# Mixer stacks sent from SBUF to SBUF, maxima masked in VectorE, x turned batch by batch, and a new order

### Which function is being tuned?

```python
x = _layernorm(x + _L0_attn_ref(x, ...), axis=-1)       # a: gated attention, 8 heads, decays by gates i and f
x = _layernorm(x + _L0_xattn_ref(x, ctx, ctx, mask, ...), axis=-1)   # b: masked attention, 16 heads of 8
x = _layernorm(x + _L0_ffn_ref(x, phi, W, b), axis=-1)  # c: MoE with soft dispatch
...
# a, in a scan over the tokens, for each head
m_new = jnp.maximum(f_t + m, i_t)
C = exp(f_t + m - m_new) * C + exp(i_t - m_new) * (k_t * v_t)
h_t = (q_t * scale) @ C / (jnp.maximum(jnp.abs(qn), jnp.exp(-m_new)) + 1e-06)
# b
score = jnp.einsum('bhqd,bhkd->bhqk', q, kk) / jnp.sqrt(HD)
score = jnp.where(mask == 0, -jnp.inf, score)
weights = jax.nn.softmax(score, axis=-1)
out = einsum('bhqk,bhkd->bhqd', weights, v) ... @ wo.T + bo
```

### Which lines change?

- The stacks are sent straight from SBUF to SBUF, part by part, into 64 rows per half, in which unused rows are zeroed beforehand; the DRAM tensors are gone.
- From the third batch on (`MASKED_BY_PE = 2`) TensorE adds no mask to the scores of the maxima; VectorE runs `tensor_tensor_reduce` (add the mask, keep the maximum) for each head instead of one reduction for two heads.
- x is turned for the MoE after each batch (`b.turn_x`), not at the MoE's start.
- The gate projections go by two halves of the output rows. The store of the gates' maxima and their first load move to ScalarE's queue, the first batch's causal additions to VectorE, most of the opening's clearing to later, and the masks behind the gates.
- `STARTS`, `PACE` and a new `FIRST` place all steps anew.

```diff
-
-                    flat = L[:].rearrange("p r b n -> p (r b n)")
-                    for n in range(4):
-                        act.wait_ge(xt_full, n + 1)
-                        act.activation(xT[:, 2 * n:2 * n + 2, :],
-                                       flat[:, 512 * n:512 * n + 512].rearrange("p (b m) -> p b m", b=2),
-                                       ACT.Copy).then_inc(xt_done, 1)
...
-                    flat = L[:].rearrange("p r b n -> p (r b n)")
-                    for n in range(4):
-                        for k in range(4):
-                            mm = pe.transpose(flat[:, 512 * n + P * k:512 * n + P * k + P],
-                                              x_all[:, 4 * n + k, :], ident[:, :])
-                        mm.then_inc(xt_full, 1)
-                    pe.wait_ge(xt_done, 4)
-                    pe.wait_ge(minus_done, 1)
                     def logits(u):
...
         pe.wait_ge(self.w_in, 16)
-        for b in range(B):
-            if b % 2 == 0:
-                pe.wait_ge(xT_in[b // 2], 16)
+        for i in range(B // 2):
+            for b in (i, i + B // 2):
+                if i % 2 == 0:
+                    pe.wait_ge(xT_in[b // 2], 16)
             for k in range(2):
-                mm = pe.matmul(G[:, k, :], self.wg[:, k, b, :], xT[:, b, :], start=b == 0, stop=b == B - 1)
+                for b in (i, i + B // 2):
+                    rows = slice(32 * (2 * b // B), 32 * (2 * b // B) + 32)
+                    mm = pe.matmul(G[rows, k, :], self.wg[:, k, b, rows], xT[:, b, :], start=i == 0,
+                                   stop=i == B // 2 - 1, skip_group_check=True)
...
         act.wait_ge(self.pre_done, 2)
         act.activation(self.gate[:], self.pre[:], ACT.Tanh).then_inc(self.tanh_done, 1)
+        act.wait_ge(self.g_done, 1)
+        act.dma_start(self.g_dram, self.g[:, :]).then_inc(self.stored, 16)
         act.wait_ge(self.m_done, 1)
         act.activation(self.em[:, :], self.m[:, :], ACT.Exp, scale=-1.0).then_inc(self.em_done, 1)
...
         dve.tensor_tensor(self.m[:, :], self.g[:, :], self.F[:, :], ALU.add).then_inc(self.m_done, 1)
-    def store(self, sp):
-        sp.wait_ge(self.g_done, 1)
-        sp.dma_start(self.g_dram, self.g[:, :]).then_inc(self.stored, 16)
-
     def turn(self, pe, banks, ident):
...
+PAIRED = {"q": (0, 0, 0, 1, 1, 2), "k": (0, 1, 2, 0, 1, 0)}
+ONES_ROW = 6
+PAIRED_IN = 16 * 6
+
+
+def spread_part(eng, parts, dst, which, part, full, slots=range(HD)):
+
+    for slot, c in enumerate(PAIRED[which]):
+        if c == part and slot in slots:
+            eng.dma_start(dst[slot:P:HD].rearrange("p h n -> p (h n)"), parts[:, part, :]).then_inc(full, 16)
+
...
+
 STARTS = {
-    "g.masks0": 0, "g.project0": 133.3, "g.scan0": 360.2, "a.qk0": 371.6, "a.split0": 409, "a.split1": 423.8,
...
+    "b.key2": 1836.8, "b.values1": 1849.0, "b.key3": 1912.0, "b.values2": 1933.1, "b.residual0": 2133.9,
+    "b.mrow0": 1936.4, "b.values3": 1974.9, "b.by_token0": 2020.2, "b.turn_out0": 2101.7, "b.output0": 2161.4,
+    "b.apply0": 2321.5, "b.turn_x0": 2346.5,
 }
-PACE = {"a": (0, 218.7, 386.1, 573.4, 787.9, 969.9, 1368.7, 1760.2),
-        "b": (0, 240.1, 473.2, 706.7, 946.2, 1237.7, 1478.2, 1716.8), "g": (0,)}
+MASKED_BY_PE = 2
+
+FIRST = {
+    "a.qk0": -291.0, "a.split0": -155.6, "a.split1": 49.1, "a.split2": 52.5, "a.send0": 8.7, "a.send1": 271.4, "a.send2": 604.6,
+}
...
     def __init__(self, banks, pairs):
-        placed = sorted((start + PACE[op[0]][b], at, op, n, b)
+        placed = sorted((FIRST.get(f"{op}{n}", start) if b == 0 else start + PACE[op[0]][b], at, op, n, b)
                         for at, ((op, n), start) in enumerate(zip(MIXER_PLAN, STARTS.values()))
...
+        masked = sc.sb("masked", [P, 4, 2, S], BF16)
...
                 sp.dma_start(gates.wg[:], w["a_wg"]).then_inc(gates.w_in, 16)
-                for n in range(1, B // 2):
+                for n in (2, 1, 3):
                     load_xT(n)
                 for dst, src in weights:
...
                 def maxima_of_gates(b, n):
+                    if b == 0:
+                        return
+                    if b == 1:
+                        sp.wait_ge(g_in[0], 16)
                     sp.wait_ge(gates.stored, 16)
                     if b >= NW:
                         wait_bank_free(sp, "a.outputs", b - NW)
                     g = gates.g_dram[rows_of(b), :].unsqueeze(0)
                     sp.dma_start(W[b % NW][:, :, 0:S], g.broadcast_to([P, NH, S])).then_inc(g_in[b % NW], 16)
-                def store_a(b, n):
-                    sp.wait_ge(a_parts_done, b + 1)
-                    for i in range(4):
-                        slots = slice(1, 5) if i < 2 else slice(0, 4)
-                        sp.dma_start(a_dram[b % 2][i, slots].rearrange("c p n -> p c n"),
-                                     aparts[R * i:R * i + R, slots]).then_inc(a_stored, 16)
-
-                def load_a(b, n):
-
-                    sp.wait_ge(a_stored, 64 * (b + 1))
-                    need(sp, p_done, 4 * (b - 1))
-                    settle(sp, spare)
-                    for half in range(2):
-                        for dst, t, slots in ((aq, 0, ((1, 0), (2, 1))), (ak, 1, ((1, 1), (0, 1)))):
-                            stack_rows(sp, dst[b % 2], half, a_dram[b % 2][2 * t + half]
-                                       .rearrange("c (d h) n -> c d (h n)", d=DQ), slots, a_stack_in[b % 2])
-
-                def store_b(b, n):
-                    sp.wait_ge(b_parts_done, b + 1)
-                    sp.wait_ge(b_again, b + 1)
-                    for half in range(2):
-                        sp.dma_start(b_dram[b % NB][half].rearrange("c p n -> p c n"),
-                                     bparts[HALF * half:HALF * half + HALF]).then_inc(b_stored, 16)
-
-                def load_b(b, n):
-
-                    sp.wait_ge(b_stored, 32 * (b + 1))
-                    if b >= NB:
-                        wait_pair_free(sp, "b.key3", b - NB, ".1")
-                    settle(sp, spare)
-                    for half in range(2):
-                        parts = b_dram[b % NB][half].rearrange("c (d h) n -> c d (h n)", d=HD)
-                        for dst, slots in ((bq, ((0, 0), (1, 1))), (bk, ((5, 1), (4, 1)))):
-                            stack_rows(sp, dst[b % NB], half, parts, slots, b_stack_in[b % NB])
+                def send_a(b, n):
+
+                    if n == 0:
+                        if b < 2:
+                            sp.wait_ge(zeroed, 4)
+                        need(sp, p_done, 4 * (b - 1))
+                        settle(sp, spare)
+                    sp.wait_ge((a_first, a_middle, a_parts_done)[n], b + 1)
+                    for which, dst, rows in (("q", aq, slice(0, HALF)), ("k", ak, slice(HALF, P))):
+                        spread_part(sp, aparts[rows], dst[b % 2], which, n, a_stack_in[b % 2])
+
+                def send_b(b, n):
+
+                    if n == 0:
+                        if b < NB:
+                            sp.wait_ge(zeroed, 5 + 2 * NB)
+                        else:
+                            wait_pair_free(sp, "b.key3", b - NB, ".1")
+                        settle(sp, spare)
+                        sp.dma_start(bq[b % NB][ONES_ROW:P:HD].rearrange("p h n -> p (h n)"), none[:, :])\
+                            .then_inc(b_stack_in[b % NB], 16)
+                    sp.wait_ge((b_first, b_middle, b_parts_done)[n], (2, 1, 1)[n] * (b + 1))
+                    for t, which, dst in ((0, "q", bq), (1, "k", bk)):
+                        spread_part(sp, bparts[:, t], dst[b % NB], which, n, b_stack_in[b % NB])
                 def max_rows(b, n):
...
+                def clear(b, n):
+
+                    for i, t in enumerate((aV, *bV)):
+                        pool.memset(t[:], 0.0).then_inc(cleared, 1)
+                        pool.wait_ge(cleared, i + 1)
+                        ones = t[:, :, :, :, DV:DV + 1] if i == 0 else t[:, :, :, HD:HD + 1]
+                        pool.memset(ones, 1.0).then_inc(ones_set, 1)
+                    for t in (none, *bq, *bk):
+                        pool.memset(t[:], 0.0).then_inc(zeroed, 1)
                 def split_a(b, n):
...
                         pool.tensor_copy(bs[:, b % 2], gates.bT[:, :, rows_of(b)]).then_inc(bs_done, 1)
+                    if b == 0:
+                        return
+                    if n == 0:
...
                     src, done = take(act, "a.qk", b)
                     need(act, a_parts_done, b)
-                    need(act, a_stored, 64 * b)
+                    if b:
+                        act.wait_ge(a_stack_in[(b - 1) % 2], A_SENT * ((b - 1) // 2 + 1))
                     settle(act, spare)
                     act.activation(az[:, :], src[:, 0:S], ACT.Copy)
-                    act.activation(aparts[:, 0:2, :], src[:, 0:S].unsqueeze(1).broadcast_to([P, 2, S]),
-                                   ACT.Copy).then_inc(done, 1)
```

(142 more changed lines are left out.)

45 lines of the change are left out of this document (17 added, 28 removed), and 21 rows, old and new, of the table STARTS.

### What does the profiler show before the change?

One profiled execution on the slowest core, in us unless ns is written; L12 is line 12 of the kernel. 1 busy time (PEld: TensorE's weight loads), 2 busy tenths in 40 slices (PEclk: granted clock), 3 DMA queues, 4 the chain that ended last, 5 costly groups with the idle time before them and its releaser, 6 DMA issues. The chain is left out here.

```text
span 542.6 us, 9624 instructions; the slowest of 8 cores (537.2 to 542.6 us)
## 1 busy us (share of the span) xinstructions
PE 435.5 (80%) x3544; PEld 248.6 (46%) x3544; DVE 344.6 (64%) x715; ACT 243.2 (45%) x478; POOL 203.0 (37%) x240
## 2 busy tenths in 40 slices
PE   4405557587979999999999959989998967888885
PEld 2203324333424434443334449878876842354343
DVE  0303886799876678686665226999899536942913
ACT  0115665636557758766446723443443310431061
POOL 3136667742360452221110114998888610001001
PEclk9855686759989999999999968999999979898899
DMA  7386442646524231312300028011112101011000
GB/s 166 101 225 205 140 127 68 175 115 212 150 48 131 65 91 29 91 41 60 96 5 2 1 58 229 19 40 55 44 40 60 31 21 48 2 31 30 1 1 10
DMA packets 40470, 41.59 MB, mean 77 GB/s; under 512 B 4444, under 2 KB 33870, under 8 KB 40040
## 3 DMA queue, kind: packets, MB, share of 16 engines
q1 hardware_dynamic: 38328, 38.13, 25.6%
q10 hardware_dynamic: 2096, 2.85, 1.6%
HBM read 32.82 MB, written 6.49 MB: 72 GB/s over the span
## 5 line engine op out<-in xcount | busy, mean ns | idle before, releaser
L1159 DVE TENSOR_REDUCE m_mx<-m_ring 128x2 f32<-128x512 f32 x128 | 81.9, 684 | 32.1 <-PE m_ring L1310 30.8
L1054 ACT ACTIVATE m_E<-m_Sc 128x1024 f32<-128x1024 f32 x64 | 62.0, 1022 | 35.4 <-PE m_Sc L1338 35.2
L435 PE MATMUL c_L<-held_c_phi,c_xT 128*128 128x128 f32 x512 | 64.6, 282 | 0.7 <-ACT c_xT L311 0.7
L435 PEld LDWEIGHTS c_L<-held_c_phi,c_xT 128*128 128x128 f32 x512 | 63.3, 198 | 3.5 <-ACT c_xT L311 1.1
L332 ACT ACTIVATE c_E<-c_L 128x1024 f32<-128x1024 f32 x32 | 32.8, 1023 | 52.6 <-PE c_L L444 50.6
L369 DVE TENSOR_REDUCE c_M<-c_L 128x128 bf16<-128x1024 f32 x32 | 38.7, 1208 | 17.4 <-PE c_L L435 17.4
L999 ACT ACTIVATE m_W<-m_W,m_bs 128x128 f32<-128x128 f32 (+1 forms) x128 | 46.1, 445 | 2.6 <-POOL m_W L917 2.6
L293 POOL TENSOR_TENSOR c_half_sum<-c_E 128x512 f32<-128x512 f32 x32 | 40.7, 1272 | 17.4 <-ACT c_E L332 15.7
L917 POOL TENSOR_TENSOR m_W<-m_W,m_future 128x1024 f32<-128x1024 f32 x16 | 37.4, 2357 | 8.4 <-DMA m_W<-gates_g_dram 8.4
L1310 PE MATMUL m_ring<-m_maskq,held_identb 128*128 128x512 bf16 x128 | 40.5, 399 | 0.0
L1338 PE MATMUL m_Sc<-m_maskk,held_identb 128*128 128x512 bf16 x128 | 38.8, 385 | 0.0
(11 more groups left out here) (297 smaller groups left out, 815.9 us busy)
## 6 DMA issues: line engine op xcount, KB each, us to landing
m_W<-gates_g_dram SPq DMA_DIRECT2D x8, 1024.0 KB, 8.5
m_b_parts<-m_bparts SPq DMA_DIRECT2D x16, 256.0 KB, 3.6
c_We<-in_c_W SPq DMA_DIRECT2D x16, 256.0 KB, 2.9
m_bq<-m_b_parts SPq DMA_DIRECT2D x32, 96.0 KB
m_bk<-m_b_parts SPq DMA_DIRECT2D x32, 96.0 KB
m_a_parts<-m_aparts SPq DMA_DIRECT2D x32, 64.0 KB, 1.9
m_aq<-m_a_parts SPq DMA_DIRECT2D x32, 48.0 KB
m_ak<-m_a_parts SPq DMA_DIRECT2D x32, 48.0 KB
```

Of the source, the lines that this page charges most:

```text
L435: mm = pe.matmul(L[:, u % RING, b, :], xT[:, b, tt * P:(tt + 1) * P], phi[:, c * P:(c + 1) * P], start=b % 4 == 0, stop=True, skip_group_c ...
L1054: act.activation(E[:, (2 * g + kt) % 4, :, :], Sc[:, i, :].rearrange("p (j q) -> p j q", j=GJ), ACT.Exp, scale=SCALE).then_inc(pair_free[i ...
L1159: dve.tensor_reduce(mx[:, qt, col:col + 2], src.rearrange("p (c k) -> p c k", c=2), AX.X, ALU.max).then_inc(done, 1)
```

### How fast was the old version?

| what (slowest core) | value |
|---|---|
| span; granted TensorE clock, mean of the core | 542.6 us; 0.895 |
| busy in the span: TensorE, VectorE, ScalarE, GpSimd | 435.5, 344.6, 243.2, 203.0 us |
| 25 to 50 us: TensorE, VectorE busy; DMA share | 4.8, 3.7 us; 0.82 |
| 100 to 125 us: TensorE, VectorE busy; granted clock | 19.3, 20.8 us; 0.71 |
| 225 to 250 us: TensorE, VectorE busy; granted clock | 25.0, 18.5 us; 1.00 |
| 300 to 325 us: TensorE, VectorE busy; granted clock | 19.0, 6.5 us; 0.82 |
| reductions of the maxima on VectorE, whole span | 128 of 684 ns, 81.9 us |
| mask matmuls of the maxima, whole span | 128 of 399 ns, 40.5 us |

### What did the forecast say?

It saw an opening of waits with no engine full, then TensorE nearly full from 200 to 275 us with VectorE likely to fill: 546.3 - 7 (opening) - 5 (middle) - 3 (handover) = 531 us, range 518 to 544 us.

### What happened to the run time?

Run time went down by 3.1%.

The changed kernel takes 529.56 us (527.77 to 529.88), where the kernel before takes 546.19 us: the ratio is 0.969, with a 95% interval of 0.967 to 0.971. The profiled execution took 529.49 us, with a span of 527.7 us on its slowest core. The prediction of 531 us is 1.4 us off; two of its three terms were not the right size.

A forecast was written before the change was run, and what follows sets the result against it.

The forecast's parts named there:

- three terms: Savings forecast at the end of the kernel: 7 us from the opening, 5 us from the middle, 3 us from the handover.
- The opening: Start of the kernel, a chain of waits with no engine full: 8 us saved, of which 7 reach the end.
- not to half: Opening: projecting two halves of the batches side by side should save about half of the gate projections' 9.45 us.
- The middle: Maxima's masks: 96 mask matmuls removed free 20 us of TensorE; dearer VectorE reductions leave 5 us of gain.
- The forecast's way to a slower kernel: Fused instruction costs 0.6 instead of 0.45 us; VectorE sets the pace, TensorE's clock falls: 556 us; slower had chance 0.11.
- little is won while the gated attention still runs: Middle: VectorE nearly full there, so nothing won; only the last batches, at 16.4 of 25 us, can follow TensorE.
- The handover: Passage to the MoE: turning x per batch gives 4 us, costs 1 us felt from turns in the mixers, net 3 us.

### Why the forecast of 531 us was right, and which terms were not

**The main cause.** Two parts make the gain of 16.6 us: TensorE, which was 96% busy in the middle, no longer adds the mask to the scores of the maxima, and the gated attention starts 8 us sooner. Maxima masked by the fused instruction on VectorE (it adds the mask and keeps the maximum, for one head at a time) are worth 9.6 us in the changed kernel (539.2 us with all masks put back on TensorE) and 9.1 us in the old one (537.7 us with this part alone). The opening is worth 8.1 us (also 537.7 us, with the old opening put back). With the handover's 0.7 us, below, that is 17.9 to 18.4 us, 1.3 to 1.8 us more than the whole; repeated runs of one kernel differ by as much, the kernel before itself had 546.2, 546.9 and 546.4 us beside the three sets of runs, and parts of a pipeline needn't add up to the last us.

**The opening: right.** The forecast was that 8 us of earlier start would bring 7 us at the end. The first output matmul of the gated attention came 7.9 us earlier by the median of the cores, and putting the old opening back made it 9.0 us late, for 8.1 us of time; with the clearing on GpSimd left in the way of the first batch as well, the start came 15.5 us late and cost 12.8 us. The steps within were partly other ones. The gate projections fell from 9.45 to 6.59 us, not to half, and ended only 1.6 us sooner (15.0 against 16.7 us), since they began 1.2 us later, when x had landed. These are the 32 matmul records of the projections on the slowest core, before and after (shortest, median and longest ns, first and last start):

```profile
L557 PE MATMUL m_Sc<-m_xT,gates_wg x32: 379/379/687, 7.2 to 16.3; 128*64 128x256 f32 x32
L543 PE MATMUL m_Sc<-xT,gates_wg x32: 379/634/637, 8.4 to 14.6; 128*32 128x256 f32 x32
```

Records of 634 ns start 0.43 us apart, those of 379 ns 0.22 us apart. Side by side, two of 32 columns start within 0.04 us of each other and the next two 0.43 us later, so a pair costs what a single one of 64 columns did. But 28 of the 32 ran at the slower rate, where before 11 had, and so the time didn't fall to half. On the slowest core the load of the gates' maxima, though issued at 25.7 instead of 23.9 us, was in 2.6 us sooner (it took 5.9 instead of 10.3 us), and the causal additions took 2.36 us on VectorE against 4.6 us on GpSimd; together that starts the decays 4.9 us earlier (34.17 against 39.02 us). The other 3.2 us of the 8.1 us by which this core's first outputs came forward lie behind the decays. Before, the first scores came at 43.8 us, later than the first decays; now they stand ready at 26 us, since their query and key work was brought forward and the stacks no longer pass through DRAM. Direct stacks in the old order, with the fused maxima but without the rest of the change, left the first output at 48.6 us by the median of the cores. Which of the opening's other moves brings how much was not run by itself.
The Trainium skill, TensorEngine Tiling (Array Packing), Key Properties, says that different tiles can load weights and multiply in parallel; the trace agrees, with two records on different columns starting 0.04 us apart and pairs following every 0.43 us.

**The middle: the right direction, a term sized at half.** The forecast counted 20 us of TensorE as freed and expected 5 us of it at the end, because each bank of two heads was to cost VectorE 0.25 to 0.35 us more and to leave it nearly full. The 20 us were right: TensorE's busy time before the MoE is 248.0 us with all masks on TensorE and 227.4 us in the changed kernel, by the medians of the cores. VectorE's price was read from the duration of a like instruction (425 ns) with the accumulator's write on top. The duration was right, 419 ns, and so was the extra instruction, 82 ns, but the price is the distance between two starts, 0.34 to 0.35 us. A bank costs 0.69 us against 0.60 us, so 96 banks add some 8 us, not 24 to 34; VectorE's busy time on the maxima rose by just that, from 81.8 to 89.8 us. From 150 to 285 us, core 1 shows this before, after, and with all masks back on TensorE (busy us of TensorE, its weight loads, VectorE, ScalarE, GpSimd; granted clock, DMA share, GB/s):

```profile
150.00:285.00 135.00, 129.60 (x1170) 54.94 (x1168) 96.59 (x214) 84.93 (x168) 38.31 (x41) 0.99 0.24 66
150.00:285.00 135.00, 120.04 (x1140) 55.18 (x1141) 107.59 (x510) 85.54 (x170) 30.93 (x35) 0.96 0.17 44
150.00:285.00 135.00, 130.96 (x1182) 56.30 (x1184) 97.40 (x219) 81.57 (x163) 30.89 (x35) 1.00 0.17 44
```

TensorE fell from 96% to 89% of the stretch and VectorE rose from 72% to 80%, neither full. This is also where the other half of the 20 us stayed: TensorE is now idle for 15.0 of the 135 us, before for 5.4. It waits 6.9 us with scores for a bank of the maxima that VectorE had not freed (before 1.3 us), while VectorE still waits 9.5 us for scores (before 25.0 us). The forecast's way to a slower kernel, VectorE setting the pace and TensorE's clock falling with it, did not come about: VectorE isn't full, and by the median of the cores the granted clock of this stretch is 0.99 before and 0.98 after.
The forecast that little is won while the gated attention still runs, and more in the last batches, held in kind. With this part alone the gain was 4.6 us at the fourth batch's output and 11.0 us when the mixers ended.
The Trainium skill, VectorE: DVE Perf Modes, Two Vector instructions with no wait between them, says that an operation that also writes out its accumulator is two instructions; the trace agrees, and shows that the second hides under the next operation here.

**The handover: wrong in size.** With x turned after each batch, and not at the MoE's start, 4 us were to be saved at the handover and 1 us lost in the mixers, net 3 us; 0.7 us were measured (530.3 us with x turned at the MoE's start again), which is no difference that can be told. The gap between the last write of x and the first logits did shrink, from 4.8 to 1.4 us on core 1. Two things took the gain back. The turns moved into the mixers, where the forecast let them cost 1 us; without them the mixers end 3.5 us sooner, of which seven turns of 0.44 us on TensorE, those ahead of the last write of x, make 3.1 us: the turns are felt in full, and not for 1 us. And the turns at the MoE's start had run mostly at the lower level of the clock, 1.2 GHz (0.56 granted), after which the first 32 matmuls of the logits ran at 2.4 GHz in 3.84 us on six of the eight cores; without them these matmuls start at 0.50 granted and take 6.52 us on core 1. In the kernel before only three of eight cores had this gain.

**Why the sum held.** The forecast was 7 us from the opening, 5 us from the middle and 3 us from the handover. The middle brought 4 us more than its term, the opening 1 us more and the handover 2 us less, and the parts add up to more than the whole. Part of the closeness is luck.

**What stays open.** With direct stacks added to the fused maxima, in the old order, the kernel took 536.6 us against 537.7 us, and its runs spread from 532.3 to 540.2 us, the longer ones by two cores at a lower granted clock. So what the direct stacks are worth by themselves isn't settled: anything from nothing to 5 us. The new order was not tried alone, and no run shows a gain by it: with the fused maxima, direct stacks and the old opening, the kernel takes 537.7 us in the new order and 536.6 us in the old. The old order with the new opening was not run. Between the first and the last batch's output of block b it looks slower than the old one: 136.3 us with the masks on TensorE, where the kernel before has 129.4 us, and 126.3 us with the fused maxima, where the old order has 120.3 us. Part of this is the turns (124.3 us without them); the first batch's output of block b comes 12 us earlier in exchange.

### What carries over to other kernels?

Price a short instruction by the distance between two starts in a full run of its like, not by its duration: here 0.345 us, where the durations are 0.42 us and 0.08 us, turned a cost of 24 to 34 us into 8. When one engine is full and its neighbour has a quarter of its time free, moving a small share of work across pays until neither is full; here half of the 20 us that were freed came out at the end, and the other half went into waits of the two engines for each other. A late first batch in a pipeline of few batches was paid for here at 0.8 to 0.9 of its size, so the chain of waits at the start is worth about as much as the full stretch behind it (8.1 and 9.6 us).

### What did the runs show of the hardware that was not expected?

- Work that looks like pure loss at a phase's start can pay for the clock of what follows, though not on every core. In the changed kernel with the turns put back at the MoE's start, the next 32 matmuls took 3.84 us on six of eight cores; with the turns moved away none of the eight was under 5.2 us, and most took 5.9 to 6.75 us. In the kernel before, only three cores had 3.84 us, and the others 6.17 to 6.21 us. Over the four profiled kernels that turn x at the MoE's start it is 21 of 32 cores, and over the four that don't, none of 32 (5.14 us at least).
- The accumulator's read (82 ns) starts before the fused operation in front of it ends by its record (266.80 us against 266.45 + 0.42 us), and the next operation starts with it.
- The same f32 matmul record of 256 columns lasts 634 ns in the first microseconds of the gate projections and 379 ns later (starts 0.43 and 0.22 us apart), while the profile gives a granted clock of 1.00 for both stretches (7 to 12 and 12 to 16.6 us of the kernel before).
